# A decoder layer: two transposes and a masked mix, moved between engines

**Trace summary.** One profiled execution on the slowest core, in us unless ns is written; L12 is line 12 of the kernel. 1 busy time (PEld: TensorE's weight loads), 2 busy tenths in 40 slices (PEclk: granted clock), 3 DMA queues, 4 the chain that ended last, 5 costly groups with the idle time before them and its releaser, 6 DMA issues.

```text
span 1284.8 us, 32828 instructions
## 1 busy us (share of the span) xinstructions
PE 1198.4 (93%) x11027; PEld 996.7 (78%) x11059; DVE 996.5 (78%) x2476; ACT 668.8 (52%) x1556; POOL 833.1 (65%) x1466
## 2 busy tenths in 40 slices
PE   3789999999999999999999999999999999999864
PEld 3678888888888888888888888878888887888742
DVE  3676788878878887887888788788878878877554
ACT  3664556555445665544566554456655444665421
POOL 3576666667766666776666677666667766666441
PEclk8899999999999999999999999999999999999987
DMA  8300000000000000000000000000000000000000
GB/s 275 113 13 14 24 21 10 24 24 24 24 24 16 8 24 24 24 24 24 16 8 24 24 24 24 24 16 8 24 24 24 24 24 16 8 22 22 13 13 24
DMA packets 64437, 37.01 MB, mean 29 GB/s; under 512 B 41488, under 2 KB 62736, under 8 KB 64144
## 3 DMA queue, kind: packets, MB, share of 16 engines
q1 hardware_dynamic: 61472, 36.50, 9.8%
q10 hardware_dynamic: 2928, 0.03, 0.1%
HBM read 23.93 MB, written 4.19 MB: 22 GB/s over the span
## 4 chain that ended last, share of the span: by engine, by line
PE 78%; DVE 10%; issue 5%; POOL 3%; ACT 2%; DMA 1%; DVEq 0%; ACTq 0%; POOLq 0%; SPq 0%
PE bank L1331 18%; PE bank L1421 16%; PE bank L1413 5%; PE bank L1304 4%; PE bank L1259 4%; PE bank L1222 2%; PE bank L1440 2%; PE bank L1401 2%; PE bank L1445 2%; PE bank L1344 2%; PE bank L1452 2%; PE bank L1239 2%; PE bank L1224 2%; PE bank L1223 2%; DVE pr L995 2%
## 5 line engine op out<-in xcount | busy, mean ns | idle before, releaser
L1331 PE MATMUL bank<-xcT,wq 128*128 128x128 f32 x2048 | 237.6, 277 | 1.6 <-ACT xcT L669 1.6
L1331 PEld LDWEIGHTS bank<-xcT,wq 128*128 128x128 f32 x2048 | 232.6, 193 | 6.2 <-issue 2.0
L1421 PE MATMUL bank<-wo,oT 128*128 128x256 f32 x1024 | 232.0, 380 | 0.0
L1421 PEld LDWEIGHTS bank<-wo,oT 128*128 128x128 f32 x1024 | 190.6, 191 | 23.8 <-issue 0.3
L892 DVE SCALAR_TENSOR_TENSOR xc<-bank,cw,xc 128x124 f32<-128x124 f32 (+2 forms) x576 | 163.8, 340 | 14.9 <-ACT xc L639 8.3
L684 ACT ACTIVATE qT<-bank,bqT 128x128 f32<-128x128 f32 x384 | 108.9, 366 | 46.7 <-PE bank L1331 46.6
L1044 DVE SCALAR_TENSOR_TENSOR h<-h,bank 128x512 f32<-128x512 f32 x64 | 44.0, 687 | 82.4 <-ACT h L723 82.4
L440 POOL TENSOR_TENSOR rq<-rq,minus_half 128x16 f32<-128x16 f32 x32 | 93.1, 2909 | 7.8 <-DVE rq L988 7.8
L462 POOL TENSOR_TENSOR pr<-pr,mx 128x512 f32<-128x512 f32 x64 | 65.4, 1043 | 41.7 <-DVE mx L1007 41.7
L452 POOL TENSOR_TENSOR pr<-pr,mask 128x512 f32<-128x512 f32 x64 | 83.0, 1314 | 14.0 <-DVE pr L995 14.0
L1001 DVE TENSOR_REDUCE mx<-pr 128x8 f32<-128x512 f32 x64 | 43.9, 686 | 55.8 <-POOL pr L452 55.8
(11 more groups left out here) (221 smaller groups left out, 3058.2 us busy)
## 6 DMA issues: line engine op xcount, KB each, us to landing
x_in<-in_x SPq DMA_DIRECT2D x32, 128.0 KB, 2.1
c_in<-in_ctx SPq DMA_DIRECT2D x32, 128.0 KB, 2.0
x_m<-in_x SPq DMA_DIRECT2D x32, 128.0 KB, 2.1
out<-x SPq DMA_DIRECT2D x32, 128.0 KB, 1.7
wq<-in_L_xattn_Wq SPq DMA_DIRECT2D x1, 2048.0 KB, 14.3
wo<-in_L_xattn_Wo SPq DMA_DIRECT2D x1, 2048.0 KB, 12.5
w_in<-in_L_attn_W_in SPq DMA_DIRECT2D x1, 1024.0 KB, 6.2
qT<-in_L_ffn_w_gate SPq DMA_DIRECT2D x1, 1024.0 KB, 10.2
```

Source lines behind the costliest of these rows:

```text
L1331: last = mm(x_Qbank[g][:, (n % 4) * P:(n % 4 + 1) * P], wq[:, c, n * HD:(n + 1) * HD], xcT[:, c, :], start=(c == 0), stop=(c == DC - 1))
L1421: last = mm(X1[:, 0:D], oT[:, n, :, :], wo[:, n, :], start=(n == 0), stop=(n == NH - 1))
```

**Timings so far.**

| what | value |
|---|---|
| median of 3 runs | 1286.94 us |
| the profiled execution: its own time, its span | 1286.54 us, 1284.8 us |
| TensorE (PE) busy | 1198.4 us, 93% |
| VectorE (DVE) busy | 996.5 us, 78% |
| GpSimd (POOL) busy | 833.1 us, 65% |
| ScalarE (ACT) busy | 668.8 us, 52% |
| chain that ended last | PE 78%, DVE 10%, issue 5%, POOL 3%, ACT 2%, DMA 1% |
| mean granted TensorE clock | 0.978 |
| L942, VectorE, PSUM + `xd`, 128x256, two a tile | mean 420 ns |
| L892, VectorE, multiply-add of 128x126 with a scalar, twelve a tile | mean 340 ns, 12 in 3.39 us |
| L729, ScalarE, square of 128x1024 | mean 1053 ns |
| L669, ScalarE, copy of `xcT`: idle before it | 129.2 us over 32 tiles, 4.0 us each |
| L416, GpSimd, `xd` | mean 1143 ns |
| L1401, TensorE, 8 f32 turns | 0.96 us in the chain |

**Reference program.**

```python
# mixer, one chunk of 64 tokens is one sequence; h: 8 heads, p: 64 channels of a head
Y_diag = jnp.einsum('bcln,bcsn,bhcls,bcshp->bclhp', Cm, Bm, Lmat, x)   # x is x * dt
y = y + x * D_param[:, None]
yf = y * jax.nn.silu(z)
rrms = jax.lax.rsqrt(jnp.mean(yf * yf, axis=-1, keepdims=True) + 1e-05)
y = yf * rrms * norm_w
return y @ W_out

# feed-forward network: 256 -> 1024 -> 256
h = jax.nn.silu(bit_linear(x, w_gate)) * bit_linear(x, w_up)
h = rms_norm(h, ln_weight)
return bit_linear(h, w_down)      # quantises h (127 steps, by row) and multiplies
```

**Patch.** Two things. The mixer's product takes both sequences in one matmul: VectorE writes the decay-weighted scores of a head into the two diagonal blocks of a 128x128 matrix whose other blocks stay zero (`mbd`), and 8 matmuls with 128 rows, 64 output partitions and 128 columns replace 32 of 64x64, all into bank M0. GpSimd's x * D is gone; VectorE's gate multiplies and adds in one instruction a channel block, four of 128x128 in place of two of 128x256. The hidden layer is turned by eight TensorE transposes into bank F1 at the start of the next pass, between the attention scores and the mixer's, and ScalarE copies them to `h_qT` as the first thing of its pass; the DMA is gone. In the sums of squares TensorE waits for `m_Xdt` in place of `m_y`.

```diff
--- before.py
+++ after.py
@@ -129,8 +129,7 @@
         seg_lo = sb("seg_lo", [P, NHM, SEQ], F32R)
         decay = sb("decay", [P, NHM, SEQ])
         gm = sb("gm", [P, SEQ])
-        mw = sb("mw", [P, NHM, SEQ])
-        xd = sb("xd", [P, XCH, P])
+        mbd = sb("mbd", [P, NHM, P])
         xdt = sb("xdt", [P, NHM, HP])
         yT = sb("yT", [P, XCH, P])
         zs = sb("zs", [P, XCH, P])
...
@@ -227,7 +226,6 @@
         x_PTbank = [X1, F1]
         x_Obank = [[X2, X1], [X0, F1]]
         x_Qbank = [X0, X1, X2, X0]
-        m_mixed = [M0[:, 0:2 * P], M2[:, 2 * P:4 * P]]
         W_CONV, W_RATE, W_SKIP, W_QK, W_SMALL, W_ATTN = 2, 2, 3, 2, 3, 3
 
         block = ctx.enter_context(nc.Block())
@@ -276,15 +274,6 @@
                 count(sp, s["out_stored"], t * 16)
                 sp.sem_inc(s["sp_waited"].sem, 1)
                 sp.dma_start(out_t[t], x3[:]).then_inc(s["out_stored"].sem, 16)
-
-            def turn_h(t):
-                after(sp, s["f_hq2"], t + 1)
-                sp.sem_inc(s["sp_waited"].sem, 1)
-                after(sp, s["f_out"], t)
-                sp.sem_inc(s["sp_waited"].sem, 1)
-                count(sp, s["f_hT"], t * 16)
-                sp.sem_inc(s["sp_waited"].sem, 1)
-                sp.dma_start_transpose(h_qT[:], h_qb[:]).then_inc(s["f_hT"].sem, 16)
 
             def body(i):
                 if not isinstance(i, int) or i + 2 < TILES:
@@ -295,8 +284,6 @@
                     load_ctx(i)
                 if not isinstance(i, int) or i > 3:
                     store(i - 4)
-                if not isinstance(i, int) or 2 < i < TILES + 3:
-                    turn_h(i - 3)
 
             load_x(1)
             for n, (w, cols) in enumerate(((w_gate, D), (w_up, D))):
@@ -335,7 +322,8 @@
             g.memset(ones[:], 1.0).then_inc(s["c_memset"].sem, 1)
             g.memset(minus_half[:], -0.5).then_inc(s["c_memset"].sem, 1)
             g.memset(pick[:], 0.0).then_inc(s["c_memset"].sem, 1)
-            pool.wait_ge(s["c_memset"].sem, 4)
+            g.memset(mbd[:], 0.0).then_inc(s["c_memset"].sem, 1)
+            pool.wait_ge(s["c_memset"].sem, 5)
             g.affine_select(out=ident[:], in_=ident[:], compare_op=ALU.not_equal, fill=1.0, base=0,
                             pattern=[[-1, P]], channel_multiplier=1).then_inc(s["c_ident"].sem, 1)
 
@@ -410,12 +398,6 @@
                 g.tensor_tensor(seg_lo[:], bcast(causal[:, :].unsqueeze(1), [P, NHM, SEQ]),
                                 bcast(dtA_lo[:].unsqueeze(2), [P, NHM, SEQ]), ALU.mult).then_inc(s["m_Rl"].sem, 1)
 
-            def m_skip(t):
-                after(pool, s["m_xs"], t + 1)
-                after(pool, s["m_y"], t)
-                g.tensor_tensor(xd[:], xc[:, 0:XCH, :], bcast(d_ch[:, :].unsqueeze(2), [P, XCH, P]),
-                                ALU.mult).then_inc(s["m_xd"].sem, 1)
-
             def m_rms(t):
 
                 ready(s["m_ssy"], t + 1)
@@ -516,14 +498,11 @@
                     g.tensor_tensor(wk_lo[:], wk, wk_hi[:].bitcast(F32), ALU.subtract).then_inc(s["p_lo"].sem, 1)
                     pool.wait_ge(s["p_hi"].sem, 2)
                     g.tensor_tensor(wv_lo[:], wv, wv_hi[:].bitcast(F32), ALU.subtract).then_inc(s["p_lo"].sem, 1)
-                if first == 0:
-                    pool.wait_ge(s["w_skip"].sem, 16 * W_SKIP)
-                if m is not None:
-                    m_skip(m)
                 if f is not None:
                     f_scales(f)
                 if first == 0:
                     pool.wait_ge(s["w_out_l"].sem, 16)
+                    pool.wait_ge(s["w_skip"].sem, 16 * W_SKIP)
                     g.tensor_tensor(w_out[:], w_out[:], bcast(nw[:, :].unsqueeze(2), [P, XCH, D]),
                                     ALU.mult).then_inc(s["p_wout"].sem, 1)
                 if ms is not None:
@@ -728,7 +707,13 @@
                 after(act, s["f_css"], t)
                 sc.activation(h_sq[:], h[:], ACT.Square, accum_out=f_sc[:, 4:5]).then_inc(s["f_ss"].sem, 1)
 
+            def f_hT_copy(t):
+                after(act, s["f_HT"], t + 1)
+                sc.copy(h_qT[:], F1[:, :].bitcast(BF16).rearrange("p (c n) -> p c n", c=FC)).then_inc(s["f_hT"].sem, 1)
+
             def body(ms, mn, m, xa, xb, f, fb, first=None):
+                if fb is not None:
+                    f_hT_copy(fb)
                 if xa is not None:
                     x_T_copy(xa)
                 if m is not None:
@@ -923,8 +908,11 @@
             def m_mix(t):
                 after(dve, s["m_Gm"], t + 1)
                 after(dve, s["m_E"], t + 1)
-                after(dve, s["m_Y"], t)
-                v.tensor_tensor(mw[:], decay[:], bcast(gm[:, :].unsqueeze(1), [P, NHM, SEQ]), ALU.mult).then_inc(s["m_Ma"].sem, 1)
+                v.tensor_tensor(mbd[0:SEQ, :, 0:SEQ], decay[0:SEQ, :, :],
+                                bcast(gm[0:SEQ, :].unsqueeze(1), [SEQ, NHM, SEQ]), ALU.mult)
+
+                v.tensor_tensor(mbd[SEQ:P, :, SEQ:P], decay[SEQ:P, :, :],
+                                bcast(gm[SEQ:P, :].unsqueeze(1), [SEQ, NHM, SEQ]), ALU.mult).then_inc(s["m_Ma"].sem, 1)
 
             def m_xdt(t):
                 after(dve, s["m_Xtr"], t + 1)
@@ -936,10 +924,9 @@
                 after(dve, s["m_Y"], t + 1)
                 after(dve, s["m_out"], t)
                 after(dve, s["m_sq"], t)
-                after(dve, s["m_xd"], t + 1)
-                for a in range(2):
-                    tokens = slice(a * SEQ, (a + 1) * SEQ)
-                    last = v.tensor_tensor(yT[:, :, tokens], m_mixed[a].rearrange("p (j l) -> p j l", j=XCH), xd[:, :, tokens], ALU.add)
+                for j in range(XCH):
+                    last = v.scalar_tensor_tensor(out=yT[:, j, :], in0=xc[:, j, :], scalar=d_ch[:, j:j + 1],
+                                                  in1=M0[:, j * P:(j + 1) * P], op0=ALU.mult, op1=ALU.add)
                 last.then_inc(s["m_y"].sem, 1)
                 after(dve, s["m_y"], t + 1)
                 v.tensor_tensor(yT[:], yT[:], zs[:], ALU.mult).then_inc(s["m_yf"].sem, 1)
@@ -1067,7 +1054,6 @@
                 after(dve, s["f_qs"], t + 1)
                 v.tensor_scalar(hl[:], hl[:], f_sc[:, 16:17], ROUND, ALU.mult, ALU.add).then_inc(s["f_hq1"].sem, 1)
                 after(dve, s["f_hq1"], t + 1)
-                count(dve, s["f_hT"], t * 16)
                 v.tensor_scalar(h_qb[:], hl[:], ROUND, None, ALU.subtract).then_inc(s["f_hq2"].sem, 1)
 
             def f_residual(t):
@@ -1126,6 +1112,8 @@
                     w_round(2)
                 if ms is not None:
                     m_spread(ms)
+                if first == 0:
+                    dve.wait_ge(s["w_skip"].sem, 16 * W_SKIP)
                 if m is not None:
                     m_gate(m)
                 if ms is not None:
@@ -1286,13 +1274,9 @@
                     after(pe, s["m_xnT"], mn + 1)
                 after(pe, s["m_Ma"], t + 1)
                 after(pe, s["m_Xdt"], t + 1)
-                pe.sem_inc(s["p_waited"].sem, 1)
-                for j in range(XCH):
-                    for a in range(2):
-                        rows = slice(a * SEQ, (a + 1) * SEQ)
-                        for u in range(2):
-                            last = mm(m_mixed[a][u * HP:(u + 1) * HP, j * SEQ:(j + 1) * SEQ], xdt[rows, 2 * j + u, :],
-                                      mw[rows, 2 * j + u, :], start=True, stop=True)
+                for n in range(NHM):
+                    last = mm(M0[(n % 2) * HP:(n % 2 + 1) * HP, (n // 2) * P:(n // 2 + 1) * P], xdt[:, n, :], mbd[:, n, :],
+                              start=True, stop=True)
                 last.then_inc(s["m_Y"].sem, 1)
 
             def m_output(t, xa):
@@ -1335,7 +1319,7 @@
             def x_sums(xa, m):
 
                 if m is not None:
-                    after(pe, s["m_y"], m + 1)
+                    after(pe, s["m_Xdt"], m + 1)
                 if xa is not None:
                     after(pe, x_q2[3], xa + 1)
                     for r in range(2):
@@ -1434,6 +1418,7 @@
                     if xb is not None:
                         after(pe, x_oT[1][1], xb + 1)
                     after(pe, s["f_qTc"], t + 1)
+                    after(pe, s["f_hT"], t)
                 else:
                     after(pe, s["f_g0"], t + 1)
                 for c in range(DC):
@@ -1445,8 +1430,14 @@
                     last = mm(F0[:, :], f_qT[:, c, :], wuT[:, c, n * 512:(n + 1) * 512], start=(c == 0), stop=(c == DC - 1))
                 last.then_inc((s["f_U0"], s["f_U1"])[n].sem, 1)
 
+            def f_h_turn(t):
+                after(pe, s["f_hq2"], t + 1)
+                for j in range(FC):
+                    last = nc.tensor.transpose(F1[:, j * 64:(j + 1) * 64].bitcast(BF16), h_qb[:, j * P:(j + 1) * P], identb[:])
+                last.then_inc(s["f_HT"].sem, 1)
+
             def f_down(t):
-                count(pe, s["f_hT"], t * 16 + 16)
+                after(pe, s["f_hT"], t + 1)
```

(6 more changed lines are left out.)

**Estimate beforehand.** The prediction took TensorE, nearly always busy in the steady loop at about 37 us a tile, as the bound. Loop 0.0, serial turns -3, longer VectorE work in the fill +1: 1286.9 - 3 + 1 = 1285 us, between 1278 and 1296.

**Outcome.** The kernel now needs 0.99% more time.

The changed kernel took 1299.91 us, the median of 4 runs (1298.71 to 1300.24), against 1286.74 us for the kernel before: ratio 1.0099, 95% interval 1.0082 to 1.0116. It is 13.2 us slower. The forecast was 1285 us, at most 1296.

A forecast was written before the change was run, and what follows sets the result against it.

The forecast's parts named there:

- Both absorb the delay, so the loop stays at 0.0 us per tile: Steady loop: TensorE's 0.46 us and VectorE's 1.52 us waits take up the mixer's later start, adding 0.0 us per tile.
- Eight full-height products take no longer than the small ones, 0.62 us: Mixer's product on TensorE: eight full-height matmuls should take no longer than 32 small ones, 0.62 us.
- The mix starts 0.2 us later: Mixer's product: it starts some 0.2 us later, with VectorE's second masked product of about 0.62 us added.
- Behind them TensorE waits 0.46 us anyway and absorbs it: Behind the mixer's products: TensorE waits 0.46 us for ScalarE's copies anyway, which absorbs the later start.
- VectorE waits 1.52 us for the tanh and absorbs its extra work: VectorE behind the mixer: its 1.52 us wait for the tanh absorbs the delay; its added work is about 1.0 us per tile.
- The eight bf16 turns fit in the gap: TensorE between scores and X projection: eight turns take some 0.3 to 0.5 us and fit in 0.57 us of idle time.
- The turn wins 3 us where the pipeline fills and drains, 1 us of it given back: Pipeline fill and drain: three serial turns gain 3 us; longer VectorE work during the fill gives back about 1 us.
- The rival named in the prediction, slow bf16 turns at 1298 us: Hidden layer's turns: 0.12 us each, 0.96 for eight, 0.57 hidden; 0.4 us on 30 tiles gives 1298 us; any slower outcome 0.25.

**Why the prediction was wrong.**

The forecast was 1285 us: the loop would stay as it was, and filling and draining the pipeline would win 2 us. The main cause of the measured 13.2 us is the mixer's product on TensorE, which comes later and lasts longer and sits on TensorE's own path. The step that failed is "Both absorb the delay, so the loop stays at 0.0 us per tile": a pass took 37.80 us in place of 37.43, which makes 8.4 us over 23 passes; the first eight passes took 7.2 us more, and the drain 2.5 us less. The whole mixer change alone made the kernel 17.8 us slower; the transposes moved to TensorE alone made it 2.4 us faster.

- **"Eight full-height products take no longer than the small ones, 0.62 us": wrong.** They took 1.02 us in the chain where nothing waited (in the timeline 1.09 us in place of 0.69). I had counted the small products as 32 when they are 16 matmuls in 32 instructions, and I left out the columns. Both forms stream 2,048 columns (32 x 64 and 16 x 128). A 128x128 f32 instruction took 7.28 us / 64 = 0.114 us, 0.89 ns a column, so 2,048 columns one after the other would take 1.82 us. By this estimate the small products (64x64, a quarter of the array each) at 0.62 us had 2.9 abreast on average, the large ones (128x64, half of it) at 1.02 us only 1.8. Half of `mbd`, which they stream, is zeros. Eight products of full height over 64 columns (1,024 in all, 1.5 abreast) took 0.62 us and left the kernel at 1286.4 us, so the second 64 columns are the cost, not the height. The large product alone, with VectorE's masked product in one piece as before, made the kernel 6.6 us slower. The Trainium skill (TensorEngine Tiling (Array Packing), Tiling Modes) lists four independent tiles for 64x64 and two for 128x64; these rates stay below those counts and stand in their order.

- **"The mix starts 0.2 us later": right in size, too small as a sum.** TensorE stood idle 0.17 to 0.19 us ahead of the product. But VectorE also makes `f_qb`, the operand of TensorE's next work, behind the masked products. With only the masked product split in two, and the small matmuls kept, `f_qb` was ready at 735.73 us and the work on it started at 735.79, the key product behind it ended 0.38 us later in the pass, and the kernel took 7.3 us more.

- **"Behind them TensorE waits 0.46 us anyway and absorbs it": wrong.** The 0.46 us was read from a row of the weight loads. They run ahead of their matmuls here (732.33 against 732.56 us for the last key product), so their idle time is not the matmuls'. The gap of the matmuls is 0.27 us, in the timeline of the kernel before:

```profile
732.33 0.19 PEld L1224 LDWEIGHTS bank<-wk_hi,c_lo 128*128 128x128 f32 x1
...
732.56 0.40 PE L1224 MATMUL bank<-wk_hi,c_lo 128*128 128x512 f32 x1
...
732.98 0.13 PEld L1440 LDWEIGHTS bank<-wgT,f_qT 128*128 128x128 bf16 x2 [0.46 <-ACT oT L711]
...
733.22 0.38 PE L1440 MATMUL bank<-wgT,f_qT 128*128 128x512 bf16 x1 [0.27 <-issue]
```

  Of those 0.27 us, 0.20 could be had; why not all of it is not shown. A delay of 0.38 us (the masked product in two pieces) and one of 0.39 (the large product) each left 0.19 us a pass. The two together, 0.64 us, left 0.44 with the turn still on the DMA, and 0.37 in the changed kernel. The Trainium skill (TensorE: Matmul & The Clock Gate, Step-by-step) says that TensorE pulls weight loads ahead of matmuls in flight; by that rule a weight load's idle time overstates the gap, and the trace agrees (0.46 us beside 0.27).

- **"VectorE waits 1.52 us for the tanh and absorbs its extra work": right for the gate.** That idle time fell to 0.91 us. With x * D left on GpSimd and a plain sum in the gate, the kernel with the rest of the mixer change took 1304.65 us, against 1304.68 us with the multiply-adds. So VectorE's total work was not the point; the place of 0.69 us of it was.

- **"The eight bf16 turns fit in the gap": right in the outcome, in part by luck.** They took 0.55 us, a little over the 0.3 to 0.5 forecast, and with them alone a pass took 37.41 us, 37.43 before. The 0.57 us was again idle time of the weight loads; the matmuls behind it had a gap of 0.41 us. The stage grew by 0.1 us, which other waits gave back.

- **"The turn wins 3 us where the pipeline fills and drains, 1 us of it given back": near for the turn, far off for the rest.** The turn alone gained 2.4 us, near the 3 forecast, but not as forecast. From the end of `h_qb` to the product that uses it, the last three tiles took 3.00 us each before, and 3.84, 1.78 and 2.19 us with the turn: 1.2 us less. The first eight passes became 1.1 us longer. The rest of the gain came in the drain, where the mean granted clock was also higher, 0.89 against 0.85; how much of it is the turn's is not shown.

  The first eight passes of the whole change cost 7.2 us more, not 1. At most 3 us of that is the longer pass of the loop (8 x 0.37). The masked product in two pieces alone cost these passes 2.2 us, the large product alone 2.0, both with GpSimd's x * D kept 6.5, and the turns alone 1.1. One part is that the product takes 1.99 us in the first pass, at a granted clock of 0.50, where it took 1.17. Another is the clock: in the changed kernel it stood at its lower level (1.2 GHz) from 104.0 to 107.4 us, after TensorE had been idle 1.29 and 0.58 us within the 4 us before. In the kernel before it was at 2.4 GHz there; with the turn put back on the DMA the same two idle stretches came without a fall, so they alone do not explain it. That costs at most 1.7 us, an estimate (half of 3.4). The other parts were not followed up.

- **The rival named in the prediction, slow bf16 turns at 1298 us,** came near the time for a reason that did not occur: the eight turns took 0.55 us and not 0.96.

What stays open: with the mixer change in place the turns win 4.8 us, alone 2.4 us. The intervals of the runs do not tell the two apart, and the spans of the profiled executions differ by 3.2 us (1301.6 to 1298.4) and 3.7 us (1284.8 to 1281.1). With the mixer change the turns do shorten the pass (37.87 to 37.80 us, over 23 passes 1.7 us); which wait gives it was not tried.

**What to carry to other kernels.**

Read idle time from the engine whose time you mean to fill: here the weight loads' rows overstated TensorE's gap (0.46 us for 0.27, 0.57 for 0.41), and one gap can be spent once only. A block-diagonal operand halved the number of matmuls but streamed its zeros: count columns, and how many parts of the array work on them at once. When an instruction is made longer, ask also what stands behind it in its engine's list, and who waits for that.

**What the runs showed of the hardware.**

- A VectorE product of 64 partitions x 512 took 0.67 to 0.69 us, that of 128 partitions x 512 0.69 us: halving the partitions saved nothing.
- An f32 product took 0.62 us as 32 instructions of 64 rows and 64 columns, 0.62 us as 16 of 128 rows and 64 columns, and 1.02 us as 16 of 128 rows and 128 columns.
- Eight bf16 turns of 128x128 took 0.55 us in the stream at a granted clock of 1.00, and 1.05 us near the end of the run with the turn alone changed, at 0.50.
- In the first pass, one masked product on VectorE took 1.76 us where all later ones took 0.69, while GpSimd multiplied 128x1024 values. In the changed kernel GpSimd did that multiplication from 23.5 to 25.4 us, ahead of the masked product (32.4 to 33.8), and the two pieces took 0.67 and 0.69 us. The cause was not isolated.
